# Mixture of experts: the order of the router's exponential and the gelu table, ups and gating while the router runs, and gating on ScalarE and GpSimd

**Profile.** How to read it: one execution, slowest core, us unless ns; L and a number is a source line. 1 busy time by engine, 2 the same in 40 slices (tenths; PEclk the granted TensorE clock), 3 DMA queues, 4 the chain that set the end, 5 groups by cost and what they waited for, 6 DMA issues and landing times.

```text
span 434.4 us, 9164 instructions; the slowest of 8 cores (432.3 to 434.4 us)
## 1 busy us (share of the span) xinstructions
PE 388.6 (89%) x3079; PEld 266.6 (61%) x3079; DVE 184.2 (42%) x496; ACT 176.3 (41%) x399; POOL 23.5 (5%) x82
## 2 busy tenths in 40 slices
PE   2989988899998999999799898999999899988896
PEld 1777665677554577656567675476666457544574
DVE  1222463266376247721332324233436526775313
ACT  1545363713337233424621323314215624776330
POOL 0601010000011010000000000000010001010000
PEclk9999999999999999999999999999999999999999
DMA  7999900000000000000000000000000000000000
GB/s 166 329 278 265 337 23 0 2 3 0 1 2 2 2 2 2 2 2 0 0 3 2 0 2 0 2 1 0 2 2 0 4 0 2 2 2 2 2 2 12
DMA packets 4635, 15.79 MB, mean 36 GB/s; under 512 B 651, under 2 KB 2475, under 8 KB 3952
## 3 DMA queue, kind: packets, MB, share of 16 engines
q1 hardware_dynamic: 4592, 15.21, 11.9%
HBM read 15.08 MB, written 0.13 MB: 35 GB/s over the span
## 4 chain that ended last, share of the span: by engine, by line
PE 69%; DVE 12%; issue 9%; ACT 7%; DMA 1%; DVEq 1%; ACTq 0%; SPq 0%; POOL 0%; POOLq 0%
PE banks L361 12%; PE banks L448 8%; PE banks L632 4%; PE banks L742 4%; PE banks L542 3%; PE banks L373 2%; PE banks L756 2%; PE banks L777 2%; DVE maxima L924 2%; PE banks L366 2%; PE banks L625 2%; PE banks L1069 2%; PE banks L1015 2%; PE banks L1003 1%; PE banks L1004 1%
## 5 line engine op out<-in xcount | busy, mean ns | idle before, releaser
L361 PE MATMUL banks<-constants 128*128 128x256 bf16 x933 | 117.3, 275 | 0.4 <-ACT arena L1703 0.4
L361 PEld LDWEIGHTS banks<-constants 128*128 128x128 bf16 x933 | 90.6, 98 | 21.5 <-issue 4.5
L866 ACT ACTIVATE arena<-banks 128x512 f32<-128x512 f32 x80 | 44.8, 595 | 25.8 <-PE banks L659 22.0
L924 DVE TENSOR_REDUCE maxima<-banks 128x2 f32<-128x512 f32 x73 | 47.2, 688 | 16.4 <-PE banks L542 11.3
L542 PE MATMUL banks<-key_stacks,query_stacks 64*128 64x256 bf16 x192 | 34.4, 267 | 1.1 <-ACT query_stacks L511 0.8
L632 PE MATMUL banks<-query_stacks,key_stacks 64*128 64x256 bf16 x192 | 30.1, 266 | 4.3 <-DVE maxima L924 3.1
L632 PEld LDWEIGHTS banks<-query_stacks,key_stacks 64*128 64x128 bf16 x192 | 14.2, 94 | 17.5 <-issue 17.2
L742 PE MATMUL banks<-arena,values_and_ones 128*32 128x256 f32 (+1 forms) x304 | 22.6, 381 | 0.0
L369 ACT ACTIVATE squared_tokens<-banks 128x256 f32<-128x256 f32 x14 | 5.4, 383 | 40.8 <-PE banks L366 40.8
L448 PE MATMUL banks<-query_parts,query_selectors 128*128 128x256 bf16 x144 | 20.7, 276 | 1.1 <-DVE query_parts L421 0.6
L384 DVE TENSOR_TENSOR normed_tokens<-banks,inverse_deviation 128x256 f32<-128x256 f32 x12 | 5.1, 425 | 36.0 <-ACT inverse_deviation L379 36.0
(11 more groups left out here) (651 smaller groups left out, 632.0 us busy)
## 6 DMA issues: line engine op xcount, KB each, us to landing
weights<-in_w SPq DMA_DIRECT2D x2, 1378.0 KB, 28.4
weights<-in_w SPq DMA_DIRECT2D x1, 1636.0 KB, 18.4
weights<-in_w SPq DMA_DIRECT2D x1, 1635.5 KB, 14.1
alibi_offsets<-in_offsets SPq DMA_DIRECT2D x2, 512.0 KB
weights<-in_w SPq DMA_DIRECT2D x1, 962.0 KB, 26.5
weights<-in_w SPq DMA_DIRECT2D x1, 961.5 KB, 24.2
key_selectors<-in_kselect SPq DMA_DIRECT2D x1, 768.0 KB, 9.0
query_selectors<-in_qselect SPq DMA_DIRECT2D x1, 768.0 KB, 9.6
```

The costliest lines, as they stand in the source:

```text
L361: nc.tensor.matmul(PS[:, bank, 0:T], ONES16[:, 0:128], ONES16[:, 0:T], start=True, stop=True)
L866: nc.scalar.activation(PT[:, n % 8, :], turned_bank(n), ACT.Exp, scale=scale).then_inc(heads_raised, 1)
L924: last = nc.vector.tensor_reduce(top, source.rearrange("p (q k) -> p q k", q=TT), AX.X, ALU.max)
```

**Starting point.**

- median of 3 runs: 436.74 us (436.70 to 436.94)
- the profiled execution's own time: 436.45 us
- its span, slowest core: 434.4 us (cores: 432.3 to 434.4)
- TensorE matmul busy: 388.6 us, 89%
- VectorE, ScalarE busy: 184.2 us (42%), 176.3 us (41%)
- GpSimd busy: 23.5 us, 5%
- feed-forward of layer 0: 79.5 to 115.7 us of the span
- TensorE, 97 to 113 us: 15.91 us busy of 16.00, granted clock 1.00
- VectorE, ScalarE, GpSimd, 97 to 113 us: 9.73, 5.46, 0.00 us busy

**Computes.**

```python
logits = xt @ gate_w.T
scores = jax.nn.softmax(logits, axis=-1)
topk_w, topk_idx = jax.lax.top_k(scores, 3)
topk_w = topk_w / (jnp.sum(topk_w, axis=-1, keepdims=True) + 1e-20)
comb = jnp.zeros((T, 15)).at[jnp.arange(T)[:, None], topk_idx].add(topk_w)
h = jnp.einsum('td,efd->etf', xt, fc1_w) + fc1_b[:, None, :]
xh, g = (h[..., :F], h[..., F:])
a = jax.nn.gelu(g, approximate=False) * xh * geglu_mult[:, None, :]
yexp = jnp.einsum('etf,edf->etd', a, fc2_w) + fc2_b[:, None, :]
y = jnp.einsum('etd,te->td', yexp, comb)
hs = xt @ s_fc1_w.T + s_fc1_b
xs, gs = (hs[..., :FS], hs[..., FS:])
ys = (jax.nn.gelu(gs, approximate=False) * xs * s_geglu_mult) @ s_fc2_w.T + s_fc2_b
return y + ys
```

**Patch.** It moves the router's exponential ahead of the gelus and drops two table loads; it issues the ups of experts 0 to 5 behind the router's product and those of 6 and 7 before the weight rows are ready; it drops the dummy matmuls inside this part. Four PSUM banks rotate instead of three. ScalarE takes the value out of PSUM with its bias for eleven experts and GpSimd multiplies it with the gelu; VectorE gates experts 6, 8, 10, 12, 14 and 16. GpSimd also scales experts 0 and 1. The buffer of gated experts holds eight, that of scaled ones four (in weights of an earlier part). In the router's chain a few small operations change places, and the second pair of transposes gets its own bank.

```diff
@@ constants @@
+GATED_BY_VECTOR = (6, 8, 10, 12, 14, 16)
...
-        m_gelu, m_gated, m_scaled = arena(512, 3, T), arena(1280, 3, T), arena(2048, 3, T)
+        m_gelu, m_value, m_gated = arena(512, 4, T), arena(1536, 3, T), arena(2304, 8, T)
+        m_scaled = WT[:, 0:4 * T].rearrange("p (a t) -> p a t", a=4)
...
         def expert_bank(e):
-            return PS[:, (0, 1, 6)[e % 3], :]
+            return PS[:, (0, 1, 6, CENTRED)[e % 4], :]
 
         def spread_at(e):
             return PS[:, 2 if e // 2 % 2 else VARIANCE, T * (e % 2):T * (e % 2) + T]
 
+        def on_vector(e):
+
+            return sum(1 for other in GATED_BY_VECTOR if other <= e)
+
+        def on_gpsimd(e):
+            return e + 1 - on_vector(e)
+
+        def wait_for_gated(engine, e):
+            if e in GATED_BY_VECTOR:
+                engine.wait_ge(gated_by_vector, on_vector(e))
+            else:
+                engine.wait_ge(gated_by_gpsimd, on_gpsimd(e))
+
         def expert_up(pe, e):
+
             value_w, gate_w, _ = expert_weights(e)
-            if e >= 3:
-                pe.wait_ge(expert_gated, e - 2)
+            if e >= 4:
+                if e - 4 in GATED_BY_VECTOR:
+                    pe.wait_ge(gated_by_vector, on_vector(e - 4))
+                else:
+                    pe.wait_ge(expert_value_ready, on_gpsimd(e - 4))
             nc.tensor.matmul(expert_bank(e)[:, 0:T], gate_w, XN[:, :], start=True, stop=True)
             nc.tensor.matmul(expert_bank(e)[:, T:2 * T], value_w, XN[:, :], start=True, stop=True).then_inc(expert_up_ready, 1)
 
         def expert_spread(pe, e):
             if e >= 6:
-                pe.wait_ge(expert_scaled, e - 2)
+                pe.wait_ge(expert_scaled, e - 4)
             for i in range(e, min(e + 2, MOE_E + 2)):
                 last = nc.tensor.matmul(spread_at(i), sel15[:, 128 * i - 256:128 * i - 128], m_rows, start=True, stop=True)
             last.then_inc(expert_spread_ready, 1)
 
         def expert_down(pe, e):
-            pe.wait_ge(expert_scaled, e + 1)
-            nc.tensor.matmul(PS[:, 3, 0:T], expert_weights(e)[2], m_scaled[:, e % 3, :], start=(e == 0), stop=False,
+            if e < 2:
+                pe.wait_ge(shared_scaled, e + 1)
+            else:
+                pe.wait_ge(expert_scaled, e - 1)
+            nc.tensor.matmul(PS[:, 3, 0:T], expert_weights(e)[2], m_scaled[:, e % 4, :], start=(e == 0), stop=False,
                              skip_group_check=True).then_inc(expert_added, 1)
 
         def expert_gelu(act, e):
             act.wait_ge(expert_up_ready, e + 1)
-            if e >= 3:
-                act.wait_ge(expert_gated, e - 2)
+            if e >= 4:
+                wait_for_gated(act, e - 4)
             bias = C("m_sb1", 2 + e) if e < 2 else C("m_b1", 2 * e - 3)
-            nc.scalar.activation(m_gelu[:, e % 3, :], expert_bank(e)[:, 0:T], ACT.Gelu, bias=bias).then_inc(expert_gelu_ready, 1)
+            nc.scalar.activation(m_gelu[:, e % 4, :], expert_bank(e)[:, 0:T], ACT.Gelu, bias=bias).then_inc(expert_gelu_ready, 1)
+            if e not in GATED_BY_VECTOR:
+                k = on_gpsimd(e)
+                if k > 3:
+                    act.wait_ge(gated_by_gpsimd, k - 3)
+                bias = C("m_sb1", e) if e < 2 else C("m_b1", 2 * e - 4)
+                nc.scalar.activation(m_value[:, (k - 1) % 3, :], expert_bank(e)[:, T:2 * T], ACT.Identity,
+                                     bias=bias).then_inc(expert_value_ready, 1)
+
+        def gate_by_gpsimd(pool, e):
+            k = on_gpsimd(e)
+            pool.wait_ge(expert_value_ready, k)
+            if e >= 10:
+                pool.wait_ge(expert_scaled, e - 9)
+            nc.gpsimd.tensor_tensor(m_gated[:, e % 8, :], m_value[:, (k - 1) % 3, :], m_gelu[:, e % 4, :],
+                                    ALU.mult).then_inc(gated_by_gpsimd, 1)
+
+        def scale_shared(pool, e):
+            pool.wait_ge(gated_by_gpsimd, e + 1)
+            nc.gpsimd.tensor_scalar(m_scaled[:, e, :], m_gated[:, e, :], C("m_smult", e), None,
+                                    ALU.mult).then_inc(shared_scaled, 1)
+
+        def gate_by_vector(dve, e):
+            dve.wait_ge(expert_gelu_ready, e + 1)
+            if e >= 10:
+                dve.wait_ge(expert_scaled, e - 9)
+            nc.vector.scalar_tensor_tensor(out=m_gated[:, e % 8, :], in0=expert_bank(e)[:, T:2 * T],
+                                           scalar=C("m_b1", 2 * e - 4), in1=m_gelu[:, e % 4, :], op0=ALU.add,
+                                           op1=ALU.mult).then_inc(gated_by_vector, 1)
 
         def expert_scale(dve, e):
-            dve.wait_ge(expert_gelu_ready, e + 1)
-            if e >= 3:
-                dve.wait_ge(expert_scaled, e - 2)
-            bias = C("m_sb1", e) if e < 2 else C("m_b1", 2 * e - 4)
-            nc.vector.scalar_tensor_tensor(out=m_gated[:, e % 3, :], in0=expert_bank(e)[:, T:2 * T], scalar=bias,
-                                           in1=m_gelu[:, e % 3, :], op0=ALU.add, op1=ALU.mult).then_inc(expert_gated, 1)
-            dve.wait_ge(expert_gated, e + 1)
-            if e >= 3:
-                dve.wait_ge(expert_added, e - 2)
-            if e >= 2:
-                dve.wait_ge(expert_spread_ready, e // 2)
-                nc.vector.scalar_tensor_tensor(out=m_scaled[:, e % 3, :], in0=m_gated[:, e % 3, :],
-                                               scalar=C("m_mult", e - 2), in1=spread_at(e), op0=ALU.mult,
-                                               op1=ALU.mult).then_inc(expert_scaled, 1)
-            else:
-                nc.vector.tensor_scalar(m_scaled[:, e % 3, :], m_gated[:, e % 3, :], C("m_smult", e), None,
-                                        ALU.mult).then_inc(expert_scaled, 1)
+            wait_for_gated(dve, e)
+            dve.wait_ge(expert_spread_ready, e // 2)
+            if e >= 4:
+                dve.wait_ge(expert_added, e - 3)
+            nc.vector.scalar_tensor_tensor(out=m_scaled[:, e % 4, :], in0=m_gated[:, e % 8, :], scalar=C("m_mult", e - 2),
+                                           in1=spread_at(e), op0=ALU.mult, op1=ALU.mult).then_inc(expert_scaled, 1)
 
...
-                for e in range(3):
+                for e in range(6):
                     expert_up(pe, e)
-                keep_warm(pe, 15, 7)
-
                 pe.wait_ge(routing, 2)
-                for e in range(2):
-                    expert_down(pe, e)
-                    expert_up(pe, e + 3)
-                keep_warm(pe, 13, 7)
+                expert_down(pe, 0)
+                expert_down(pe, 1)
+                expert_up(pe, 6)
                 pe.wait_ge(weights_split, 4)
                 nc.tensor.transpose(PS[0:45, 2, 0:128].bitcast(BF16)[:, 0:128], m_parts[:, 0, :], ident16[:, :])
                 nc.tensor.transpose(PS[0:45, 2, 0:128].bitcast(BF16)[:, 128:256], m_parts[:, 1, :],
                         ident16[:, :]).then_inc(tiles_transposed, 1)
-                keep_warm(pe, 4, 7)
-                pe.wait_ge(routing, 16)
+                nc.tensor.transpose(PS[0:15, 7, 0:128], m_weight[:, 0, :], K("ident"))
+                nc.tensor.transpose(PS[0:15, 7, 128:256], m_weight[:, 1, :], K("ident")).then_inc(tiles_transposed, 1)
+                expert_up(pe, 7)
                 pe.wait_ge(weight_rows_ready, 1)
-                nc.tensor.transpose(PS[0:15, 2, 0:128], m_weight[:, 0, :], K("ident"))
-                nc.tensor.transpose(PS[0:15, 2, 128:256], m_weight[:, 1, :], K("ident")).then_inc(tiles_transposed, 1)
-                keep_warm(pe, 5, 7)
-                pe.wait_ge(weight_rows_ready, 2)
                 expert_spread(pe, 2)
                 expert_spread(pe, 4)
-                keep_warm(pe, 5, 7)
                 for e in range(2, MOE_E + 2):
+                    if e + 6 < MOE_E + 2:
+                        expert_up(pe, e + 6)
                     expert_down(pe, e)
-                    if e + 3 < MOE_E + 2:
-                        expert_up(pe, e + 3)
                     if e % 2 == 1 and e + 3 < MOE_E + 2:
                         expert_spread(pe, e + 3)
+                pe.wait_ge(weight_rows_ready, 2)
                 nc.tensor.matmul(PS[:, 3, 0:T], mb2[:, :], m_rows32, start=False, stop=True,
                         skip_group_check=True).then_inc(product_ready, 1)
...
-                load_table(ACT.Gelu, 8)
-                expert_gelu(act, 0)
-                expert_gelu(act, 1)
-                load_table(ACT.Exp, 9)
                 act.wait_ge(routing, 2)
                 nc.scalar.activation(m_exp[:, :, 0:15], m_exp[:, :, 0:15], ACT.Exp).then_inc(activation_ready, 1)
-                load_table(ACT.Gelu, 10)
-                for i in range(7):
-                    expert_gelu(act, 2 + 2 * i)
-                    expert_gelu(act, 3 + 2 * i)
-                expert_gelu(act, 16)
+                load_table(ACT.Gelu, 8)
+                for e in range(MOE_E + 2):
+                    expert_gelu(act, e)
...
```

(44 more changed lines are left out.)

**Forecast.** TensorE was taken to set the expert loop's pace: loop from 90.3 us, 15.4 us of work and 0.8 us of waits put the last down near 106.1 us, 8.3 us earlier, everything behind shifting: 428.4 us, between 426.4 and 431.0.

**After the run.** Faster: a run takes 1.8% less time than it did.

The kernel takes 429.14 us (428.46 to 429.65) against 436.84 us for the kernel before on the same chip: a ratio of 0.982, 95% interval 0.981 to 0.984, that is 7.7 us less. The profiled execution took 429.29 us, its span is 427.6 us (cores: 425.0 to 427.6), the granted clock 1.00 on every core.

What follows compares the result with a forecast made beforehand.

Steps and rivals of the forecast that it cites:

- The router's exponential ahead of the gelu table: Router's chain: one of two table loads leaves; logits ready at 80.7 us, exponential at once, gelus start near 82.6 us.
- More ups during the router: TensorE before the loop: first six ups done near 85.2 us; 9 ups at 0.86 us left for the loop.
- What ends last before the loop: Shared expert on GpSimd: products 0.61 us, two scalings 0.9 us; second down at 87.0 us, loop at 90.3 us.
- GpSimd's and ScalarE's share of the gating: In the loop: ScalarE's 28 operations (13.3 us) and GpSimd's stay under TensorE's 15.4 us.
- The loop: TensorE from 90.3 us: 9 ups, 15 downs, 11 spreads, 15.4 us, plus 0.8 us waiting; last down near 106.1 us.
- the wait at the end: End of the loop: some 0.8 us of TensorE waiting, where VectorE's scalings at 0.48 us outlast the downs.
- The way to a slower kernel that I had named: ScalarE's Identity with bias cannot share gelu table: loads add 28 us, kernel about 447 us; chance of slower 0.05.

**Why the prediction was right, and which term was off.**

The main cause of the gain is TensorE's order of work around the router. TensorE sets the end of the part from the router's product to the bias product. It has 17 experts with three products of 0.43 us each to do there, and in the kernel before it did nothing useful for long stretches while VectorE computed the router's top three: it waited or ran dummy matmuls. The change puts three more experts' ups (2.6 us) into that time, starts the router's chain sooner, and takes the waits out of the last downs. The part fell from 35.5 to 28.8 us, and the kernel from 436.84 to 429.14 us.

- **The router's exponential ahead of the gelu table: right, a smaller share.** I had the exponential follow the logits at once, and the gelus start near 82.6 us; the rows show 80.95 and 82.60 us. Moving the exponential alone, in the kernel before, took it from 436.64 us (measured beside it) to 434.84 us. Put back behind the gelus of experts 0 and 1 in the changed kernel, with TensorE's idle filled by dummy matmuls, it cost 1.8 us (430.97 against 429.14). I had written that one of two table loads leaves the router's chain; the change drops two of three, and none stands ahead of the exponential any more.
- **More ups during the router: right, the larger share.** With the exponential moved and nothing else the part was 33.5 us, with the whole change 28.8. Of these 4.7 us, 0.5 lie ahead of the first spread. Behind it the part fell by 4.2 us, from 22.4 to 18.2 (with the exponential moved alone it is still 22.4): three ups at 0.86 us are 2.6, and the last spread with the three downs behind it, 3.0 us before (112.00 to 115.00) and 1.7 us after (106.80 to 108.50), are 1.3. The last 0.3 is a difference of two: the dummy matmuls between the first spreads and the loop are gone (1.11 us from the first spread to the loop's first product before, 92.58 to 93.69; 0.54 us after, 90.27 to 90.81), and about 0.3 us is lost again behind that, most of it in a wait ahead of a down at 106.2 us. These shares are counted in the traces of the two kernels; no run made the ups early and left the rest.
- **What ends last before the loop: right.** I had put GpSimd's scaling of the shared expert there, with the second down at 87.0 us; it started at 87.40, and the loop at 90.8 us instead of 90.3:

  ```profile
  90.81 0.70 PE L1025 MATMUL banks<-normed_tokens,weights 128*128 128x256 f32 x2
  ```

  GpSimd's operations were slower than the rows of before said: 0.73 us for a product where I had used 0.61. The router's weights were split at 86.21 us and not near 85.3, which cost nothing, since TensorE came to the transposes at 88.86 us. With the downs of experts 0 and 1 moved behind the first spreads the kernel took 427.55 us, 1.6 us less.
- **GpSimd's and ScalarE's share of the gating: of no effect on the loop, as I had it.** I had counted TensorE as the loop's limit and the others as staying under it. With the gates of experts 2 to 16 all on VectorE the kernel took 428.8 us against 429.1, inside the scatter of the runs, and the part was as long to 0.1 us.
- **The loop: the term that was mis-sized.** I had counted 15.4 us of TensorE work and 0.8 us of waits at the end, with 0.22 us for a pair of spreads, and put the last down 8.3 us earlier, at 106.1 us. It started near 107.9 us, 6.5 us earlier: 0.5 us is the later start of the loop, the rest is here. A pair of spreads costs 0.53 us, since the step from matmuls over 128 rows to one over 45 and back leaves the weight loader idle for 0.33 and 0.21 us. The loop takes 3.11 us for two experts, exactly as before, where my terms give 2.8. Six such steps at 0.31 us are 1.9 us, and the wait at the end was 0.4 us instead of 0.8. With the spreads over 128 rows a pair of experts took 2.81 us and the kernel 427.31 us. The Trainium skill says in "TensorEngine Tiling (Array Packing)", Key Properties, that a change of tiling mode drains TensorE. The idle on both sides of the 45-row matmuls, gone with 128 rows, agrees with that, though no trace here names the mode of a matmul.
- **Where it could have been read.** In the trace of the kernel before the weight loader has the same idle of 0.33 us ahead of the spreads, and again behind the bias product over 15 rows, where the next dummy matmul waits for no semaphore:

  ```profile
  96.45 0.11 PEld L1010 LDWEIGHTS banks<-arena,sel 45*128 45x128 bf16 x2 [0.33 <-issue]
  ...
  99.56 0.11 PEld L1010 LDWEIGHTS banks<-arena,sel 45*128 45x128 bf16 x2 [0.33 <-issue]
  ...
  115.62 0.55 PEld L361 LDWEIGHTS banks<-constants 128*128 128x128 bf16 x6 [0.33 <-issue]
  ```

  A loop whose pace (3.11 us) is over the sum of its matmuls, with the same gap where nothing is waited for, pays a cost of the engine.

The sum was 428.4 us and the time 429.14. The part gained 6.6 us and not 8.3, 0.3 us came behind it, and 0.8 us I could not place. So the mechanism held and one term was 1.9 us too small, and that the total came within 0.7 us of the forecast is partly luck: the 1.1 us outside the part were in no term of mine.

The way to a slower kernel that I had named, two table loads for each of eleven value copies, did not come: between 82.6 us and the last gelu ScalarE shows no load, and its operations took 0.48 us each.

**What to carry to other kernels.**

Ask of a chain that others wait for what can be done meanwhile by the engine that sets the end, and count the work moved there: ups put into the router's wait paid, work taken off VectorE, which had room, did not. When dummy matmuls are dropped, check each wait that is left: at idles of 1.12 us (the kernel after) and 1.56 us (the kernel before) the clock stayed, at 2.29 us it fell on six of eight cores and cost 2.7 us (433.64 against 430.97 with the idle filled). Among matmuls over 128 rows, a small one over fewer rows can cost more than its length (0.53 us for a pair of spreads over 45 rows, 0.22 us over 128); padding it with zero rows took the kernel from 429.14 to 427.31 us.

**What the runs showed of the hardware.**

**VectorE next to GpSimd.** Some of the router's operations on 30 columns are slower while GpSimd works. The last operation of the split of the weights in the kernel after, then in the kernel with the exponential's order alone, where GpSimd is idle:

```profile
85.61 0.60 DVE L2126 TENSOR_TENSOR small_arena<-small_arena 128x30 bf16<-128x30 f32 x1
```

```profile
88.75 0.19 DVE L2098 TENSOR_TENSOR small_arena<-small_arena 128x30 bf16<-128x30 f32 x1
```

GpSimd's scaling ran from 84.51 to 85.46 us and its next product from 85.44 to 86.16, and the operation ended at 86.21. It cost nothing here, since TensorE came to the transposes at 88.86. The Trainium skill, "SBUF — State Buffer", section "Who interferes with whom", says that a VectorE instruction with two SBUF inputs contends with a GpSimd instruction that reads SBUF, over a pair of ports that it calls "an exclusive lock". This operation has two SBUF inputs, and its 0.60 us against 0.19 agree with contention; whether it was blocked wholly meanwhile, these rows don't tell.

**GpSimd.** A scaling of 128x256 with a column operand (0.94 us) took longer than a product of two such tensors (0.73 us); the gap of an operation that waits for GpSimd's own last one was 0.17 us (84.34 to 84.51 us in the kernel after).

**The clock.** The same idle of TensorE, 2.29 us, did not lower the clock on every core: the changed kernel with the exponential put back behind the gelus of experts 0 and 1, and no dummy matmuls, shows 0.991 to 0.996 as the mean of the span on six cores and 1.000 on two.

**TensorE.** The idle of 0.33 us of the weight loader also stands ahead of the first transpose in the kernel after (88.86 us), which has 128 rows and 45 columns and whose weights had long been split; behind the transposes there is none of 0.21 us. So fewer columns may cost something too; no run here changes them.
